# A graph network's first pass with deeper rings and source statistics in it, and its first edge stage normalising four units ahead on two engines

## What was changed

In the first pass the ring of queries grows from 2 to 8, of edge attributes from 3 to 4, and of node rows from 8 to 16 units; a query is loaded again once its comparison is done, not its count, and ScalarE signs three queries ahead. GpSimd issues all 99 source gathers in this pass, with one semaphore per ring slot, and VectorE takes the statistics of 24 of the 33 source units in it, one after every fourth row unit from the 21st on. In the first edge stage the rows are normalised four units ahead; ScalarE keeps the sources' rows (three activations a unit), and VectorE takes the destinations' (three tensor_scalars a unit), whose relu moves into the copy after the transpose and into the difference.

```diff
...
-        got_x_src, got_x_dst = sem("got_x_src"), sem("got_x_dst")
+        src_got = [sem(f"src_got{k}") for k in range(RING)]
+        got_x_dst = sem("got_x_dst")
         got_h = [sem(f"got_h{i}") for i in range(ROUNDS - 1)]
...
         MOMENT_STEPS = 6
+        edge_stats = sb("edge_stats", [P, 2 * E_TILES, 6])
+        e_seen = sem("e_seen")
+
+        def source_stats(dve, u):
+
+            dve.wait_ge(src_got[u % RING], 16 * J * (u // RING + 1))
+            for t in range(u * J, u * J + J):
+                last = nc.vector.bn_stats(edge_stats[:, t:t + 1], src_h[:, t:t + 1])
+            last.then_inc(e_seen, 1)
+
...
         def pool_round1(pool):
-            yield from gather(src_h, x, src_idx, got_x_src)
+            for t, task in enumerate(gather(src_h, x, src_idx, None, [src_got[t // J % RING] for t in range(E_TILES)])):
+                u = t // J
+                if t % J == 0 and u >= RING:
+                    yield lambda u=u: pool.wait_ge(src_got[u % RING], 16 * J * (u // RING))
+                yield task
             yield from gather(dst_h, x, dst_safe, got_x_dst)
-            yield lambda: pool.wait_ge(got_x_src, ALL_TILES)
             yield lambda: pool.wait_ge(got_x_dst, ALL_TILES)
-        BESIDE_MOMENTS = 7 * E_TILES // 10
-        ASK_RING, E_RING = 2, 3
+        BESIDE_MOMENTS = E_TILES + EDGE_UNITS - RING
+        ASK_RING, E_RING, X_RING = 8, 4, 16
+        STATS_EVERY, STATS_LAG, STATS_BESIDE = 4, 20, 24
         E_SLOTS = [len(range(k, EDGE_UNITS, E_RING)) for k in range(E_RING)]
...
         with phase() as st:
-            x_rows = sb("x_rows", [P, RING, U * C // P], stack=st)
+            x_rows = sb("x_rows", [P, X_RING, U * C // P], stack=st)
             x_stats = sb("x_stats", [P, DENSE_UNITS * J, 6], stack=st)
-            x_loaded = [sem(f"x_loaded{k}", st) for k in range(0, RING, 2)]
+            x_loaded = [sem(f"x_loaded{k}", st) for k in range(0, X_RING, 2)]
             x_seen, x_step, x_rooted, x_scaled = (sem(n, st) for n in ("x_seen", "x_step", "x_rooted", "x_scaled"))
...
                         w = width(u // RING, u % RING, DENSE_UNITS)
-                        sp.dma_start(x_rows[:, u % RING:u % RING + w], dense_rows(x)(u // RING, u % RING, w)).then_inc(x_loaded[u % RING // 2], 16)
+                        slot = u % X_RING
+                        sp.dma_start(x_rows[:, slot:slot + w], dense_rows(x)(u // RING, u % RING, w)).then_inc(x_loaded[slot // 2], 16)
...
                     load_query(v)
+                for u in range(RING, X_RING, 2):
+                    load(u)
                 for u in range(0, DENSE_UNITS, 2):
                     sp.wait_ge(x_seen, min(u + 2, DENSE_UNITS))
-                    load(u + RING)
+                    load(u + X_RING)
                     if u % ASK_EVERY == 2 and u >= 6:
                         v = u // ASK_EVERY - 1
-                        sp.wait_ge(counted, v + 1)
+                        sp.wait_ge(parted, v + 1)
                         load_query(v + ASK_RING)
...
                     pe.wait_ge(e_loaded[v % E_RING], 16 * (v // E_RING + 1))
-                    wait(pe, e_copied, v - 1)
+                    wait(pe, e_copied, v)
                     for j in range(J):
...
                 for u in range(DENSE_UNITS):
-                    dve.wait_ge(x_loaded[u % RING // 2], 16 * (u // RING + 1))
+                    slot = u % X_RING
+                    dve.wait_ge(x_loaded[slot // 2], 16 * (u // X_RING + 1))
                     stats_u = unit_of(x_stats, u)
                     for j in range(J):
-                        last = nc.vector.bn_stats(stats_u[:, j:j + 1], x_rows[:, u % RING:u % RING + 1, j * C:(j + 1) * C])
+                        last = nc.vector.bn_stats(stats_u[:, j:j + 1], x_rows[:, slot:slot + 1, j * C:(j + 1) * C])
                     last.then_inc(x_seen, 1)
...
                         back_tasks[u]()
+                    if u % STATS_EVERY == 0 and 0 <= u - STATS_LAG < STATS_EVERY * STATS_BESIDE:
+                        source_stats(dve, (u - STATS_LAG) // STATS_EVERY)
...
                     load_edges(v)
+                def take_sides(v):
+                    if v < EDGE_UNITS:
+                        act.wait_ge(q_loaded[v % ASK_RING], 32 * (v // ASK_RING + 1))
+                        nc.scalar.activation(side[v % ASK_RING][0:RANK_TILES, :], query[v % ASK_RING][:], ACTF.Sign, bias=tile_bias[:]).then_inc(sided, 1)
+
+                for v in range(3):
+                    take_sides(v)
                 for v in range(EDGE_UNITS):
-                    act.wait_ge(q_loaded[v % ASK_RING], 32 * (v // ASK_RING + 1))
-                    nc.scalar.activation(side[v % ASK_RING][0:RANK_TILES, :], query[v % ASK_RING][:], ACTF.Sign, bias=tile_bias[:]).then_inc(sided, 1)
-                    if v:
-                        edges_out(v - 1)
-                edges_out(EDGE_UNITS - 1)
+                    edges_out(v)
+                    take_sides(v + 3)
                 act.wait_ge(x_step, MOMENT_STEPS)
...
                 OUT = 16 * len(h_dests)
-                NORM_AHEAD = 2 if edge else 4
+                NORM_AHEAD = 4
                 STORE_LAG = 6 if norm else 2
...
                                 sp.wait_ge(normed_act, u + 2)
+                                sp.wait_ge(normed_dve, u + 2)
                                 sp.wait_ge(carried, u + 2)
...
                         elif edge_norm:
-                            pe.wait_ge(normed_act, u + 1)
+                            pe.wait_ge(normed_dve, u + 1)
                         else:
...
                         if edge:
+                            if edge_norm:
+                                pe.wait_ge(normed_act, u + 1)
                             for j in range(J):
...
                         act.wait_ge(turned, u + 1)
-                        nc.scalar.activation(h_t[k % 2][0:C, :], turn[0:C, 0:U], ACTF.Relu if norm else ACTF.Copy).then_inc(h_t_ready, 1)
+                        nc.scalar.activation(h_t[k % 2][0:C, :], turn[0:C, 0:U], ACTF.Relu if norm or edge_norm else ACTF.Copy).then_inc(h_t_ready, 1)
...
                         wait(act, diff_done, u - RING + 1)
-                        for first, source, dest in ((0, v_in, v), (E_TILES, h_in, h)):
-                            shift, rstd = (unit_of(edge_moment[:, m, first:first + E_TILES], u) for m in (SHIFT, RSTD))
-                            for j in range(J):
-                                last = nc.scalar.activation(dest[:, k, j:j + 1, :], source[:, k, j:j + 1, :], ACTF.Relu,
-                                                            bias=shift[:, j:j + 1], scale=rstd[:, j:j + 1])
+                        shift, rstd = (unit_of(edge_moment[:, m, 0:E_TILES], u) for m in (SHIFT, RSTD))
+                        for j in range(J):
+                            last = nc.scalar.activation(v[:, k, j:j + 1, :], v_in[:, k, j:j + 1, :], ACTF.Relu,
+                                                        bias=shift[:, j:j + 1], scale=rstd[:, j:j + 1])
                         last.then_inc(normed_act, 1)
...
+                    def norm_dve_edges(i, k):
+
+                        u = RING * i + k
+                        dve.wait_ge(in_loaded[k // 2], IN * (i + 1))
+                        wait(dve, diff_done, u - RING + 1)
+                        shift, rstd = (unit_of(edge_moment[:, m, E_TILES:2 * E_TILES], u) for m in (SHIFT, RSTD))
+                        for j in range(J):
+                            last = nc.vector.tensor_scalar(h[:, k, j:j + 1, :], h_in[:, k, j:j + 1, :], rstd[:, j:j + 1], shift[:, j:j + 1],
+                                                           ALU.mult, ALU.add)
+                        last.then_inc(normed_dve, 1)
+
...
                         out_, h_, n_ = (b[:, k:k + w].rearrange("p w j c -> p (w j) c") for b in (diff, h, n))
-                        if norm:
+                        if norm or edge_norm:
                             nc.vector.scalar_tensor_tensor(out=out_, in0=h_, scalar=0.0, in1=n_, op0=ALU.max, op1=ALU.subtract
...
-                    if norm:
+                    norm_h = norm_dve_edges if edge_norm else norm_dve
+                    if norm or edge_norm:
                         for k in range(NORM_AHEAD):
-                            norm_dve(0, k)
+                            norm_h(0, k)
                     if edge:
...
                                     take_diff(*last)
-                        if norm and exists(*later, units):
-                            norm_dve(*later)
+                        if (norm or edge_norm) and exists(*later, units):
+                            norm_h(*later)
...
         with phase() as st:
-            edge_stats = sb("edge_stats", [P, 2 * E_TILES, 6], stack=st)
-            e_seen, e_step, e_rooted, e_scaled = (sem(n, st) for n in ("e_seen", "e_step", "e_rooted", "e_scaled"))
```

(14 more changed lines are left out.)

## The computation

```python
h = jnp.maximum(_layernorm(x, axis=-1), 0.0)
x = x + gru_network(h)        # three rounds of the lines below
h = jnp.maximum(_layernorm(x, axis=-1), 0.0)
x = x + attention_network(h)  # 8 heads over the same edges
# one round of gru_network:
m = x @ weight[i]
agg = jax.ops.segment_sum(m[src], dst, num_segments=N_NODES)
gi = agg @ w_ih.T + b_ih
gh = x @ w_hh.T + b_hh
r = sigmoid(i_r + h_r); z = sigmoid(i_z + h_z)
n = tanh(i_n + r * h_n)
x = (1.0 - z) * n + z * x
```

## Where the time went without the edit

| what | before |
|---|---|
| measured time, median of 2 | 2146.01 us (2144.82 to 2147.19) |
| the profiled execution, its own time | 2138.47 us |
| its span | 2136.7 us |
| TensorE clock granted, mean | 0.81 of full |
| first pass | about 27 to 337 us of the span |
| serial statistics stretch | about 612 to 652 us; 99 source tiles 15.90 us, 99 destination tiles 15.88 us |
| first edge stage | about 653 to 955 us |
| granted clock, 200 to 300 us / 700 to 740 us / 1260 to 1360 us | 0.52 / 0.74 / 1.00 |

### One profiled run, no edit

How to read it: one execution, slowest core, us unless ns; L and a number is a source line. 1 busy time by engine, 2 the same in 40 slices (tenths; PEclk the granted TensorE clock), 3 DMA queues, 4 the chain that set the end, 5 groups by cost and what they waited for, 6 DMA issues and landing times. The chain is left out here.

```text
span 2136.7 us, 28079 instructions
## 1 busy us (share of the span) xinstructions
PE 1530.4 (72%) x6458; PEld 1113.8 (52%) x6458; DVE 1404.0 (66%) x3211; ACT 979.6 (46%) x2047; POOL 774.5 (36%) x704
## 2 busy tenths in 40 slices
PE   2454448999933666659899969788399788358885
PEld 1222225666622444436666658666278566247774
DVE  3222247999994333337889957699668699856664
ACT  0111117888833333435666623266333356245552
POOL 4700007773000000007750000188500388577775
PEclk9855558999967777779999989899789899655565
DMA  4644425665412111115654445478546488523220
GB/s 123 156 127 122 122 81 150 176 173 157 142 47 83 67 63 60 59 43 150 176 167 148 147 132 170 135 209 235 141 159 213 153 230 235 159 56 83 64 72 24
DMA packets 218956, 278.20 MB, mean 130 GB/s; under 512 B 27687, under 2 KB 183049, under 8 KB 218879
## 3 DMA queue, kind: packets, MB, share of 16 engines
q1 hardware_dynamic: 188255, 234.49, 35.5%
q0 software_dynamic: 22176, 33.12, 7.1%
q10 hardware_dynamic: 8448, 9.74, 1.5%
HBM read 171.52 MB, written 87.25 MB: 121 GB/s over the span
## 5 line engine op out<-in xcount | busy, mean ns | idle before, releaser
L179 POOL DMA_INDIRECT src_h<-h_table,src_row x198 | 237.5, 1199 | 791.3 <-POOLq L141 731.6
L708 PE MATMUL all_gates<-w_h,all_h_t 97*128 97x288 f32 x1572 | 427.3, 408 | 0.0
L708 PEld LDWEIGHTS all_gates<-w_h,all_h_t 97*128 97x128 f32 x1572 | 279.3, 191 | 56.6
L708 PE MATMUL edge_gates<-w_h,edge_h_t 97*128 97x288 f32 x594 | 225.0, 465 | 0.0
L712 PE MATMUL edge_gates<-w_f,edge_agg_t 97*128 97x288 f32 x594 | 220.3, 457 | 0.0
L768 ACT ACTIVATE all_rz<-all_gates 128x576 f32<-128x576 f32 x262 | 170.4, 650 | 104.1 <-PE all_gates L708 99.3
L768 ACT ACTIVATE edge_rz<-edge_gates 128x576 f32<-128x576 f32 x99 | 64.4, 650 | 301.6 <-PE edge_gates L712 299.0
L179 POOL DMA_INDIRECT src_h<-in_x,src_idx x99 | 98.2, 992 | 263.5 <-POOLq L141 209.3
L179 POOL DMA_INDIRECT dst_h<-x_edge,dst_row_idx x99 | 122.6, 1238 | 183.6 <-POOLq L141 153.7
L812 DVE TENSOR_TENSOR_SCAN edge_agg_t<-edge_goes_on,edge_agg_t,edge_agg_ps 96x384 f32<-96x384 f32 x99 | 99.4, 1004 | 111.7 <-PE edge_agg_ps L692 111.1
L379 PE MATMUL apart<-side,tile_step 102*126 102x384 f32 x66 | 54.1, 924 | 145.8 <-ACT side L535 145.8
(11 more groups left out here) (212 smaller groups left out, 3409.9 us busy)
## 6 DMA issues: line engine op xcount, KB each, us to landing
h_table<-all_h_new SPq DMA_DIRECT2D x130, 288.0 KB, 2.3
x_rows<-in_x SPq DMA_DIRECT2D x65, 288.0 KB
all_h_in<-in_x SPq DMA_DIRECT2D x65, 288.0 KB
all_h_in<-h_table SPq DMA_DIRECT2D x65, 288.0 KB
edge_v_in<-src_h SPq DMA_DIRECT2D x48, 288.0 KB
edge_goes_on<-goes_on SPq DMA_DIRECT2D x48, 288.0 KB
all3b_h_in<-h_table SPq DMA_DIRECT2D x33, 288.0 KB
all3b_x_in<-in_x SPq DMA_DIRECT2D x33, 288.0 KB
```

Source lines behind the costliest of these rows:

```text
L179: yield lambda t=t: nc.gpsimd.indirect_dma_start(dest[:, t] if len(dest.shape) == 3 else dest[:, t:t + 1], None, table, bass.IndirectOffse ...
L708: last = nc.tensor.matmul(gates[par][:, j, 0:G3], h_t[par][:, P * j:P * (j + 1)], w_h[:], start=True, stop=True)
```

## Measured

New time over old: 0.8513, so faster.

| what | before | after |
|---|---|---|
| measured time, median of 2 | 2146.01 us | 1823.89 us (1822.40 to 1825.38) |
| ratio, 95% interval | | 0.8513 [0.8474, 0.8552] |
| span of the profiled execution | 2136.7 us | 1820.7 us |
| mean granted TensorE clock | 0.81 | 0.85 |

What follows compares the result with a forecast made beforehand. Round trips, not engine work, were taken to bound the first pass (queries) and first edge stage (normalised rows). From 2146 us, 116, 12 (statistics) and 162 came off, giving 1856 us, range 1820 to 1890.

Steps and rivals of the forecast that it cites:

- First pass, the mechanism: First pass: ScalarE waits for a query asked only after the count before last; 23 of 33 query units took 200 us.
- the wait goes: First pass: with eight queries ahead and rows 16 units deep, ScalarE's wait for a query disappears and transfers stay.
- First pass, the term that was mis-sized: First pass: 8.7 to 5.2 us per query unit, from 4.4 us of transfers at about 85% use; about 116 us out.
- Statistics: Serial stretch before the edge stage: 24 of 33 source units of statistics leave it, worth 12 us.
- The gathers moved out of the dense stage: Dense stage: moving gathers out is worth nothing there, since VectorE is fully busy in it.
- Edge stage: First edge stage: four units ahead removes the serial loop, 9.1 to 3.9 us a unit at full clock; 162 us out.
- the start and the end of the stage: First edge stage: start and end keep some of the 170 us, leaving 162 us.
- The strongest rival: Both cycles held by links that stay, added VectorE work costing the little won; about 2150 us; within 2% given 0.02.
- The stages after the first edge stage: Later stages: the forecast said they should not move.

## Afterwards

### Why the prediction was right, and which terms were off

**The way and the size.** The forecast was 1856 us with a range of 1820 to 1890; the time is 1823.89 us, inside, near the lower end. The main cause of the outcome is that two round trips no longer set the pace: the query's in the first pass, worth about 147 us to the start of the dense stage (which came at 325.5 us and comes at 178.8), and the normalising's in the first edge stage, worth 154.7 us (301.4 to 146.7 us). Each was put back by itself: with two queries, asked again after the count, the kernel took 1974.51 us and the pass its old length; with normalising two units ahead it took 1956.54 us. The closeness of the sum owes something to luck: the first pass gave 33 us more than its term and the edge stage 7 us less.

**First pass, the mechanism: right, but one wait stayed.** The forecast said that ScalarE's wait for a query, asked only after the count before last, bounds the pass. Putting back only the depth of two brought 102.6 us back, and the condition on the count the other 42 us. The forecast did not name the condition as a part of its own; it moves projection and count in or out of the loop and is worth 1.2 us a query unit. The forecast also said that the wait goes. It did not: ScalarE waited for queries for 183.7 of 200 us before and still for 65.1 of 100 us. But it no longer sets the pace, since with the row ring put back to 8 units ScalarE waited for the projection instead and the row statistics took 131.0 us against 129.2.

**First pass, the term that was mis-sized.** The forecast took 116 us out: from 8.7 to 5.2 us a query unit. Measured over the whole pass it was from 8.4 to 3.9 us, and the stretch shrank by 149.5 us. The error is in the new pace: transfer work of 4.4 us was divided by an assumed use of 85%, for which the forecast gives no reason (in the page before no slice of 53 us has a DMA share of 90% or more). That is 0.8 of the 1.3 us. With three queues fed far ahead the engines were full, 99.6% of the time from 60 to 160 us, and moved 290 GB/s. The other 0.5 us is the work itself, 3.9 us a unit and not 4.4: 23 whole turns in 200 us had made the old unit and its work a little too large, q1 went from 3.6 us a MB (30.9% of 200 us for 17.12 MB) to 3.4 (61.6% of 100 us for 18.14 MB), and the gathers on q0 from 5.4 to 3.9; q10 went the other way, from 3.2 to 3.4.

That the transfers are the new bound is shown by the waits and by a run: after the change VectorE waited for rows 36 times in the pass, 29.4 us, and with 29 loads of edge attributes left out it waited 8.4 us, the pass was 16.0 us shorter and the kernel took 1803.37 us. TensorE is close behind. The forecast had it at 4.3 us a unit at half clock, and it takes 4.2 us there (comparisons began at 103.64 and 107.86 us, clock 0.50), which is longer than the 3.9 us of the pass. It keeps up by the stretches at the full clock, at 2.3 us a unit (79.32 and 81.59 us); VectorE waited for TensorE for only 6.2 us in the whole pass, and in the 100 us from 60 us on TensorE waited for VectorE for 8.8 us.

The Trainium skill, in "DMA: Bandwidth & Descriptors", section "Issuing engines are not separate DMA queues", says that transfers started by different engines run on the same 16 DMA engines and interleave. The trace agrees: the shares of the three queues add up to 99.6% of the 16 engines' time, and a store on ScalarE's queue landed after 6.5 us instead of 1.9.

**Statistics: right.** The forecast was 12 us for taking the statistics of 72 of the 99 source tiles in the first pass and not in the serial stretch. The stretch from the dense stage's first normalised row to the first destination statistic shrank by 10.8 us. The gathers moved out of the dense stage were worth nothing there, as forecast: from its first to its last normalised row on VectorE it took 274.5 us before and 275.2 us after.

**Edge stage: the mechanism right, the size 7 us off.** The forecast was a series of matmul, sigmoid, activations and transposes at 9.1 us a unit at a low clock, going to 3.9 us at full clock, worth 170 us less 8 for the start and the end of the stage. The stage runs at 3.9 us a unit, at a granted clock of 1.00 from 520 to 620 us, and the gain is 154.7 us. The term that was off is the old pace: 22 turns in 200 us made it 9.1 us a unit, and over the whole stage it was 8.8. That is 10 us too much. The start and the end were allowed for well enough: 33 x 4.9 us are 161 us, so they kept 6 us of the gain where 8 were taken. With the distance of two put back the stage took 277.2 us; with everything on ScalarE but four ahead, 149.2 us. So the distance is what mattered; the second half of the change, normalising on two engines, is worth 24.2 us with two units ahead and 2.5 us with four.

Part of this gain is the clock. TensorE's records are busy for 188.7 us at a granted clock of 0.75 before and for 125.8 us at 0.93 after, for the same matmuls. These are 63 us of busy time; taken off a series in which nothing else runs beside the matmuls they would be 63 of the 155 us, which is an estimate, as no run changed the clock alone. With the distance of two put back the clock was 0.73 and the busy time 187.6 us again: in the loop with its waits TensorE ran partly at the lower level (1.2 GHz). The Trainium skill, in "TensorE: Matmul & The Clock Gate", section "Part 1: The HAM clock gate", says that a hardware block watches how busy the array is and gates its clock by it. The traces of this stage agree in direction (TensorE busy for 62% of the stretch at 0.75, and for 84% at 0.93); the first pass after the change does not, where TensorE was busy for all of the 20 us from 140 us on, at 0.50.

**The strongest rival** was that both cycles are held by links that stay, with about 2150 us. It is refuted in both stages: a query unit went from 8.4 to 3.9 us and an edge unit from 8.8 to 3.9, and the kernel takes 1823.89 us.

**What stays open.** The stages after the first edge stage, which the change leaves alone, are 3.8 us shorter in the profiled execution. The runs of the kernel before on one chip lie between 2133 and 2147 us, and with all normalising on ScalarE the same later stages took 16 us more in its profiled execution, so no cause can be read from this. In the first pass the fourth slot of edge attributes and the signing three queries ahead were never put back, so whether the new pace needs them is not known. When the edge loads were left out TensorE's granted clock rose as well, from 0.59 to 0.81, and no run separates the two.

### What to carry to other kernels

When no engine is busy most of the time in a stage (here TensorE, the busiest, for 50% of the first pass and 62% of the edge stage), follow the wait around until it closes, and count how many units in flight the ring allows: the fix here was depth and an earlier condition for the reload, not faster instructions, and moving work to another engine added 2.5 us to what four units of distance gave. Estimate the new pace from the next bound at full use, with a lower use as the slow end of the range: here the 16 DMA engines went from 43% to full. Take the old pace from the first and last instruction of the whole stage and not from whole turns in a window: here that would have given 8.4 and 8.8 us and not 8.7 and 9.1. A wait that stays in the listing need not cost anything: ask whether the engine that ends the stage waits. In the edge stage the loop cost twice, in the wait and in the lower clock.

### What the runs showed of the hardware that was not expected

- The 16 DMA engines held a busy share of 1.00 for 100 us at 290 GB/s, with row loads of 1152-byte pieces, broadcast queries and gathers of 384-byte rows in three queues, and took 3.4 us for a MB on the largest queue, where at 43% busy it had been 3.6 (3.9 against 5.4 for the gathers, but 3.4 against 3.2 on ScalarE's queue).
- In the first pass TensorE was 92.5% busy by the records at a mean granted clock of 0.59, between its levels of 1.2 and 2.4 GHz (0.50 and 1.00), while from 520 to 540 us, in the edge stage, it was busy for 19.21 of 20 us at 1.00. From 140 to 160 us in the first pass it was busy without a gap and the clock stayed at 0.50. What decides it here was not tried.
- The clock that a stretch shows need not be the one it ran at. With a row ring of 8 it reads 1.00 from 60 to 80 us, and a pair of comparison matmuls took 1.65 us there, as where it reads 0.50 in the kernel after the change; where it reads 1.00 there, a pair took 0.91 us. Check the clock by the duration of one kind of matmul before two traces are compared by it.
